# Two attention layers on eight cores: order of transposes, LUT chunks and the first rotary queries

### Which function is being tuned?

```python
x = L0_attn_x; xn = layernorm(x)                       # x: (4, 512, 256)
s = attention0(xn)   # 16 heads, latent queries/keys/values, rotary part, causal softmax
g = silu(experts(xn))   # top 2 of 7 experts, and a shared one
x = x + s * g
xn = layernorm(x)
s = attention1(xn)   # 16 heads, RMS norms of the latents, rotary part, causal softmax
w = lut[idx]; g = silu(down(silu(gate(xn)) * up(xn)))   # weights looked up in a table of 16
x = x + s * g

# each attention, for every head:
scores = q @ k.T * scale;  attn = softmax(where(causal, scores, -inf));  out = attn @ v
```

### Which lines change?

Four things are moved. (1) TensorE makes a head's first two transposes (of the head two back) one before each of the first two score tiles and the rest behind them; ScalarE copies these two ahead of the head's exponentials, and the rest behind the early ones. (2) The value product is put ahead of an even head's scores, and the product that spreads the inverse sums, with its copy, goes to the odd head before. (3) Layer 0's heads build 2 chunks (2 and 3, two leaves a head in heads 4 to 11) instead of 6; the experts take chunks 4 to 7, the stage between 8 and 9, the start of layer 1's heads 10 and 11; layer 1's heads build four, 12 to 15, each over three heads (3, 3 and 2 leaves) in heads 1 to 12, which built none. (4) The rotary part of the first pair's queries is multiplied and added on VectorE, three operations, instead of on GpSimd.

```diff
--- before.py
+++ after.py
@@ -61,8 +61,20 @@
 LUT_BITS = 4
 WORD = 4
 
-LUT_RAMP, LUT_HEADS0, LUT_EXPERTS, LUT_BETWEEN = (range(0, 2), range(14, 16)), range(2, 8), range(8, 12), range(12, 14)
+LUT_RAMP, LUT_EXPERTS, LUT_BETWEEN = (range(0, 2), range(10, 12)), range(4, 8), range(8, 10)
 LEFT, RIGHT, ALL_LEAVES = range(0, LUT_HALF // 2), range(LUT_HALF // 2, LUT_HALF), range(LUT_HALF)
+
+
+def by_head(first, chunks, head, heads):
+
+
+    share = -(-LUT_HALF // heads)
+    parts = {head + heads * n + i: (chunk, range(LUT_HALF)[share * i:share * (i + 1)])
+             for n, chunk in enumerate(range(first, first + chunks)) for i in range(heads)}
+    return parts, {head + heads * n + heads - 1: first + n for n in range(chunks)}
+
+
+LUT_HEADS = by_head(2, 2, 4, 4), by_head(12, 4, 1, 3)
 HALVES = 2
 
 
@@ -698,6 +710,7 @@
     TILES = len(SEES)
     EARLY = max(TILES - 1, 1)
     PARTS = range(TILES // 2), range(TILES // 2, TILES)
+    SOON = min(2, TILES)
     FIRST = tuple(min(i for i in range(TILES) if SEES[i] > j) for j in range(w.QT))
     BACK = 3
     KINDS_ROPED = ("rope", "key") if layer == 0 else ("rope",)
@@ -708,7 +721,7 @@
     at = offsets(PLAIN[layer])
 
 
-    chunk_of = {} if layer else dict(enumerate(LUT_HEADS0))
+    leaves_at, ends_at = LUT_HEADS[layer]
     with Stage(nc, f"{w.name}_hd{layer}") as k:
         starts = [sum(SEES[:i]) for i in range(TILES + 1)]
 
@@ -865,30 +878,30 @@
             for h in range(HEADS):
                 p, e = divmod(h, 2)
                 ahead = e == 0 and p + 1 < PAIRS
+                if e == 0 and p >= 2:
+                    values(p - 2)
                 for i in range(EARLY):
+                    if h >= 2 and i < SOON:
+                        turn(h - 2, i)
                     scores(h, i)
                 if e == 1 and folds and p + 2 < PAIRS:
                     fold(p + 2)
                 if ahead:
                     queries(p + 1)
-                if e == 0 and p >= 2:
-                    spread(p - 2)
-                    values(p - 2)
                 if h >= 2:
-                    for i in PARTS[0]:
+                    for i in range(SOON, TILES):
                         turn(h - 2, i)
+                if e == 1 and p >= 1:
+                    spread(p - 1)
                 if ahead and layer == 0:
                     keys(p + 1)
                 for i in range(EARLY, TILES):
                     scores(h, i)
                 if layer == 0 and h == HEADS - 3:
                     rest.tensor_probs(nc, pe)
-                if h >= 2:
-                    for n, i in enumerate(PARTS[1]):
-                        turn(h - 2, i)
-                        if layer == 0 and h >= HEADS - 2:
-                            rest.tensor_project(nc, pe, 2 * (h - HEADS + 2) + n)
-            spread(PAIRS - 2)
+                if layer == 0 and h >= HEADS - 2:
+                    for n in range(2):
+                        rest.tensor_project(nc, pe, 2 * (h - HEADS + 2) + n)
             values(PAIRS - 2)
             if layer == 0:
                 for m in range(DC):
@@ -947,27 +960,29 @@
                 lut_leaves(nc, act, g, lut, chunk)
             for h in range(HEADS):
                 p, e = divmod(h, 2)
+                if h >= 2:
+                    for i in range(SOON):
+                        copy_turned(h - 2, i)
                 for i in range(EARLY - 1):
                     exps(h, i)
                 if e == 0 and p + 1 < PAIRS:
                     queries(p + 1)
                 exps(h, EARLY - 1)
+                if layer == 0 and h == HEADS - 2:
+                    rest.scalar_weights(nc, act, 0)
+                if h >= 2:
+                    for i in range(SOON, TILES):
+                        copy_turned(h - 2, i)
                 if e == 1 and folds and p + 2 < PAIRS:
                     fold(p + 2)
-                if layer == 0 and h == HEADS - 2:
-                    rest.scalar_weights(nc, act, 0)
-                if e == 0 and p >= 2:
-                    copy_spread(p - 2)
-                if h >= 2:
-                    for i in range(TILES):
-                        copy_turned(h - 2, i)
+                if e == 1 and p >= 1:
+                    copy_spread(p - 1)
                 for i in range(EARLY, TILES):
                     exps(h, i)
-                if p in chunk_of:
-                    lut_leaves(nc, act, g, lut, chunk_of[p], (LEFT, RIGHT)[e])
+                if h in leaves_at:
+                    lut_leaves(nc, act, g, lut, *leaves_at[h])
                 if h == 3 and layer == 0:
                     router.scalar(nc, act)
-            copy_spread(PAIRS - 2)
             for i in range(TILES):
                 copy_turned(HEADS - 2, i)
             if layer == 0:
@@ -996,6 +1011,16 @@
                     wait(dve, s.rp_done, 2 * (r - 1))
                     nc.vector.tensor_tensor(RM[:, r % 2, 0:cols], src, cos, ALU.mult).then_inc(s.rp_read, 1)
                     nc.vector.stream_shuffle(RS[:, r % 2, 0:cols], src, SWAP).then_inc(s.rp_read, 1)
+                    if r == 0:
+                        first_queries()
+
+            def first_queries():
+
+                dve.wait_ge(s.rp_read, 2)
+                nc.vector.tensor_tensor(RS[:, 0, 0:NQ], RS[:, 0, 0:NQ], st.qsin, ALU.mult).then_inc(s.rp_mult, 1)
+                dve.wait_ge(s.rp_mult, 1)
+                for rows, q in ((slice(LAT, P), QE), (slice(0, LAT), QO)):
+                    nc.vector.tensor_tensor(q[rows, 0, :], RM[rows, 0, 0:NQ], RS[rows, 0, 0:NQ], ALU.add).then_inc(s.rp_done, 1)
 
             def maxes(h, i):
                 dve.wait_ge(s.s_ready, TILES * h + scored(i))
@@ -1024,11 +1049,10 @@
                     invert(h - 1)
                 if e == 1 and folds and p + 2 < PAIRS:
                     folds.vector(nc, dve, p + 2, p + 2 - FOLDED)
-                if e == 1:
-                    if p - 1 in chunk_of:
-                        lut_select_last(nc, dve, g, lut, chunk_of[p - 1])
-                    if layer == 0 and p in (0, 3):
-                        lut_prepare(nc, dve, g, lut, 1 + p // 3)
+                if h - 2 in ends_at:
+                    lut_select_last(nc, dve, g, lut, ends_at[h - 2])
+                if layer == 0 and h in (1, HEADS - 1):
+                    lut_prepare(nc, dve, g, lut, 1 + h // 2 // 7)
                 if e == 0 and p + 1 < PAIRS:
                     turns(p + 1)
                 for i in range(EARLY, TILES):
@@ -1044,8 +1068,8 @@
                         router.vector_probs(nc, dve)
                 if layer == 0 and h == HEADS - 3:
                     rest.vector_probs(nc, dve)
-                if e == 0 and p - 1 in chunk_of:
-                    lut_select_first(nc, dve, g, lut, chunk_of[p - 1])
+                if h - 1 in ends_at:
+                    lut_select_first(nc, dve, g, lut, ends_at[h - 1])
             invert(HEADS - 1)
             out_scale(PAIRS - 2)
             if layer == 0:
@@ -1060,6 +1084,8 @@
             def turns(p):
                 for i, kind in enumerate(KINDS_ROPED):
                     r = NK * p + i
+                    if r == 0:
+                        continue
                     cols, sin = (NQ, st.qsin) if kind == "rope" else (w.T, st.sin)
                     pool.wait_ge(s.rp_read, 2 * (r + 1))
                     wait(pool, s.rp_done, 2 * r)
```

### What did one profiled run look like?

One profiled execution on the slowest core, in us unless ns is written; L12 is line 12 of the kernel. 1 busy time (PEld: TensorE's weight loads), 2 busy tenths in 40 slices (PEclk: granted clock), 3 DMA queues, 4 the chain that ended last, 5 costly groups with the idle time before them and its releaser, 6 DMA issues. The chain is left out here.

```text
span 409.5 us, 5602 instructions; the slowest of 8 cores (398.9 to 409.5 us)
## 1 busy us (share of the span) xinstructions
PE 324.8 (79%) x1727; PEld 236.7 (58%) x1727; DVE 209.8 (51%) x477; ACT 241.1 (59%) x620; POOL 115.0 (28%) x108
## 2 busy tenths in 40 slices
PE   4674856897697799897977878876699999879993
PEld 4553544575475567786867757543455555645451
DVE  1538666568566722459999944346433333411111
ACT  3475457776878555786867555747666666752100
POOL 1024441632643522264633100202342222100000
PEclk9887787988988999999999996968999999999999
DMA  5630123105000022285516044000000000000001
GB/s 152 201 129 3 46 71 118 47 19 160 10 0 5 1 85 85 70 281 169 149 48 214 2 124 135 0 0 0 2 1 2 0 2 0 2 0 2 0 0 43
DMA packets 12690, 24.36 MB, mean 59 GB/s; under 512 B 2272, under 2 KB 6768, under 8 KB 12656
## 3 DMA queue, kind: packets, MB, share of 16 engines
q1 hardware_dynamic: 12656, 23.96, 18.8%
HBM read 23.55 MB, written 0.41 MB: 58 GB/s over the span
## 5 line engine op out<-in xcount | busy, mean ns | idle before, releaser
L930 ACT ACTIVATE first_hd_probs<-first_hd_s_ps,first_hd_negmax 128x128 f32<-128x128 f32 (+2 forms) x96 | 45.0, 470 | 37.3 <-DVE first_hd_negmax L1003 36.9
L329 ACT ACTIVATE first_all_lut_leaf<-first_all_lut_bits,first_all_lut_table,first_all_lut_steps 128x268 f32<-128x268 uint8 x112 | 58.7, 598 | 0.0
L1003 DVE TENSOR_REDUCE first_hd_negmax<-first_hd_s_ps 128x1 f32<-128x128 f32 (+2 forms) x96 | 37.3, 418 | 39.0 <-PE first_hd_s_ps L832 38.0
L840 PE MATMUL first_hd_t_ps<-first_all_identity,first_hd_probs 128*128 128x128 f32 x192 | 36.0, 285 | 24.4 <-ACT first_hd_probsT L937 17.5
L840 PEld LDWEIGHTS first_hd_t_ps<-first_all_identity,first_hd_probs 128*128 128x128 f32 x192 | 21.8, 142 | 40.3 <-issue 28.0
L1066 POOL TENSOR_TENSOR first_hd_RS<-first_hd_RS,first_at0i_sin 128x384 f32<-128x384 f32 x16 | 16.7, 1044 | 80.2 <-DVE first_hd_RS L998 80.1
L937 ACT ACTIVATE first_hd_probsT<-first_hd_t_ps 128x128 f32<-128x128 f32 (+2 forms) x48 | 17.3, 388 | 19.3 <-PE first_hd_t_ps L840 19.2
L937 ACT ACTIVATE first_probsT<-first_hd_t_ps 128x128 f32<-128x128 f32 (+2 forms) x48 | 17.0, 385 | 14.8 <-PE first_hd_t_ps L840 14.8
L1066 POOL TENSOR_TENSOR first_hd_RS<-first_hd_RS,first_loaded_ahead 128x384 f32<-128x384 f32 x8 | 8.0, 996 | 61.2 <-DVE first_hd_RS L998 61.2
L997 DVE TENSOR_TENSOR first_all_gate<-first_hd_fold_ps,first_at0i_cos 128x384 f32<-128x384 f32 x16 | 8.8, 552 | 27.6 <-PE first_hd_fold_ps L78 27.6
L831 PE MATMUL first_hd_s_ps<-first_at0i_KE,first_hd_QE 128*128 128x128 f32 (+2 forms) x48 | 18.1, 485 | 5.8 <-POOL first_at0i_KO L1071 4.5
(11 more groups left out here) (250 smaller groups left out, 849.3 us busy)
## 6 DMA issues: line engine op xcount, KB each, us to landing
first_weights_to_fold<-in_fold SPq DMA_DIRECT2D x8, 640.0 KB, 4.2
first_at0i_stage_fold<-in_fold SPq DMA_DIRECT2D x8, 448.0 KB, 3.9
first_all_lut_index<-in_index SPq DMA_DIRECT2D x4, 536.0 KB, 4.6
first_at_moe_raw_up<-in_w_up SPq DMA_DIRECT2D x8, 256.0 KB, 3.6
first_at_moe_raw_gate<-in_w_gate SPq DMA_DIRECT2D x8, 256.0 KB, 3.5
first_at_moe_raw_down<-in_w_down SPq DMA_DIRECT2D x8, 256.0 KB, 2.7
first_at0i_stage_plain<-in_plain SPq DMA_DIRECT2D x8, 192.0 KB, 3.8
first_plain<-in_plain SPq DMA_DIRECT2D x1, 1024.0 KB, 7.9
```

The source lines that it names most:

```text
L329: nc.scalar.activation(out, lut_bits(g, 0, chunk), ACT.Identity, bias=g["table"][:, 2 * i:2 * i + 1], scale=g["steps"][:, i:i + 1]).then_i ...
L840: mm = nc.tensor.transpose(t_ps[n % 2][:, j * P:(j + 1) * P], PR[:, h % BACK, starts[i] + j, :], ident[:])
L930: nc.scalar.activation(PR[:, h % BACK, starts[i]:starts[i + 1], :], score(h, i).rearrange("p (j n) -> p j n", j=SEES[i]), ACT.Exp, bias=NM ...
L1003: nc.vector.tensor_reduce(NM[:, h % BACK, i:i + 1], score(h, i), AX.X, ALU.max, negate=True).then_inc(s.max_done, 1)
```

### How fast was the old version?

| | before |
|---|---|
| median of 3 runs, us | 414.48 (413.04 to 415.82) |
| the profiled execution's own time, us | 411.69 |
| its span, slowest core (core 7), us | 409.5 |
| spans of cores 0 to 7, us | 402.1, 408.9, 401.4, 407.6, 400.7, 406.4, 398.9, 409.5 |
| core 7: PE busy, us (share) | 324.8 (79%) |
| core 7: ACT busy, us (share) | 241.1 (59%) |
| core 7: DVE busy, us (share) | 209.8 (51%) |
| core 7: POOL busy, us (share) | 115.0 (28%) |

### What was predicted before the run?

No engine is full in layer 0's heads, where ScalarE's list sets the pace; TensorE sets it in layer 1's. The terms -11 - 4 + 6 + 0 sum to -9 us, so 405.5 us, with 8 in 10 for 397 to 415 us.

### Did it help?

New time over old: 0.9931, so faster.

The changed kernel takes 409.75 us against 412.6 us (medians of 16 runs each); the ratio is 0.9931, with a 95% interval of 0.9908 to 0.9953. It is faster by 0.7%, where 9 us, or 2.2%, were forecast. Some executions of every kernel fall in a slower state, at a lower clock (one of these 16, at 426.03 us), and the ratios leave them out. Spans of cores 0 to 7 in the profiled execution: 395.7, 403.7, 400.1, 404.0, 398.3, 407.9, 398.0, 402.9 us.

A forecast was written before the change was run, and what follows sets the result against it.

The forecast's parts named there:

- the second term: Layer 0's heads, whole stage: early transposes and copies win back a quarter of TensorE's 14.9 us idle time, -4 us.
- The first term: Layer 0's heads: four chunks leave, 32 leaves or 19.2 us of ScalarE, a bit over half comes off: -11 us.
- The third term: Layer 1's heads: 19.2 us of leaves enter, ScalarE nearly as full as TensorE, exponentials late; a third charged: +6 us.
- The rival forecast of a slower kernel: Layer 0 gains only -4 us, layer 1's leaves cost +10 us: 420.5 us; slower by over 1% had chance 0.11.
- The first queries on VectorE: Little saved, since the first maxima stand behind the start's table chunks: 0.

### Why was the prediction wrong?

The forecast was 405.5 us, a gain of 9 us from 414.48; measured were 2.85 us (412.6 to 409.75). The direction was right, the size was less than half. Its sum had three terms: -11 us for the four table chunks that leave layer 0's heads, -4 us for the early transposes and copies, +6 us for the chunks in layer 1's heads.

**The main cause of the small gain: the reordering takes back most of what the moved chunks give.** With the chunks moved alone, in the old order and with the first queries left on GpSimd, the kernel took 402.32 us (ratio 0.9757, 0.9674 to 0.9840). The whole change takes 409.75 us (0.9931, 0.9908 to 0.9953), so the rest of it costs 7.4 us. With the new order and the chunks of before the kernel took 421.05 us (ratio 1.0208, 1.0123 to 1.0293), slower than before the change. The loss lies in the heads. The time up to layer 0's first score (35.0 and 34.4 us) and from its heads to layer 1's first score (116.7 and 115.3 us) is no longer in the whole change than with the chunks alone.

**The step that failed is the second term: that the early transposes and copies would win back 4 us, with nothing charged for what the new order does to layer 1.** The 4 us were a share of the 14.9 us in 80 in which TensorE stood idle ahead of transposes. On core 7 that idle time was 10.9 us with the chunks moved alone and 4.6 us in the whole change, and the 6.3 us were not gained: layer 0's heads took 112.9 and 113.4 us. With the chunks of before, the new order did not shorten the idle time (14.8 to 18.7 us on the odd cores, 14.9 to 17.3 before), and layer 0's heads took 137.8 us against 128.3. In layer 1 the heads took 90.9 us with the chunks alone and 98.1 us with the whole change. In place of -4 us stands +7.4 us.

**The mechanism of that loss, shown for layer 1.** The new order puts the last score tile of a head behind the third transpose and, in odd heads, the spread of the inverse sums. When TensorE made the last score tile first and nothing else was changed (in layer 0 its keys went with it), the kernel took 404.02 us (ratio 0.9805, 0.9755 to 0.9856), and layer 1's heads 92.1 us instead of 98.1. So its place costs 6.0 of the 7.2 us. The trace of the changed kernel shows how: the transpose waits for ScalarE's copies, which stand behind the leaves, and the leaves stand behind the last tile's exponential, a ring of leaves, copies, transpose, score, maximum, exponential. Two rivals fell. Leaving out four of VectorE's five predicated copies for layer 1's chunks left its heads at 98.4 us. Setting the same leaves one by one behind the exponentials, and not in a row, gave 96.7 us. A third, that ScalarE is simply full, does not fit the 404.02 us, which were reached with all its work in place.

**The clock is the smaller part of it.** Leaving out the first 20 us, layer 1's heads took 78.1 us on the odd cores in the changed kernel and 70.9 us with the chunks alone, at a mean granted clock of 0.97 (0.94 on core 5, 0.98 on the others) and 0.995 (0.98 on core 3, 1.00 on the others). If all of the time stretched with the clock, 0.025 of 78.1 us would be about 2 us of the 7.2, an estimate. The runs do not separate it further.

**What stays open.** The value product ahead of the scores, tried alone in the old order, made the kernel 5.4% slower (435.19 us, ratio 1.0536, 1.0476 to 1.0595), but there its copies come later than in the change; what it costs inside the change was not measured. Nor is the cause known of the 9.5 us that the new order costs layer 0's heads when these hold six chunks. Moving the last score tile did not help the odd cores there (116.3 us against 113.4).

**The first term was too small.** Layer 0's heads fell by 15.4 us on the odd cores with the chunks alone (128.3 to 112.9), not by 11. The forecast took a bit over half of 19.2 us of ScalarE, 32 leaves at 600 ns. That counts overlaps twice, as four leaves in a row took 2.10 us; ScalarE's busy time in layer 0's heads fell by 16.2 us on core 7 (82.4 to 66.2). So nearly all of the leaves' own time came off. The clock is not the whole reason: on core 7 it rose from 0.86 to 0.91 over these heads, but on core 3 it was 0.90 and 0.89, and the heads there still took 14.0 us less (127.9 to 113.9). It fits with the leaves standing in a ring of waits in layer 0 too, which no run shows.

**That layer 0 as a whole came out as forecast was luck.** The first two terms make -15 us, and its heads fell by 14.9 us (128.3 to 113.4). But the chunks gave 15.4 us of it, and the early transposes and copies gave none.

**The third term was about right for the old order and wrong for the new one.** +6 us were charged for leaves in layer 1; in the old order they cost 5.1 us (85.8 to 90.9), in the new one 10.9 us (87.2 to 98.1). Its reason, ScalarE nearly as full as TensorE, did not hold: on core 7 of the changed kernel ScalarE is busy 69.98 us of 98, TensorE 80.32. The rival forecast of a slower kernel had +10 us here, because the leaves stand ahead of the next head's copies. That is one link of the ring above; the last score tile behind the third transpose was missing in it, and its -4 us for layer 0 was far off.

**The first queries on VectorE**, charged at 0, show no gain. Layer 1's first maxima start at once behind the start's last predicated copy, at 286.24 us in the kernel before and at 268.39 in the changed one (core 7), as was argued. Behind them TensorE waits for an exponential, 2.47 us before and 4.47 us in the changed kernel, and in the first 20 us of layer 1's heads the clock is 0.91 before, 0.86 with the chunks alone and 0.83 in the changed kernel. This part was not run alone, so whether it costs something there is open.

**A leaf's price held**: 600 ns before, 598 ns after. The Trainium skill, "ScalarE: Activation LUTs", section "What ACT_TABLE_LOAD costs", gives 186 ns + 0.833 ns per element, 93 ns more for each operand that is a pointer, and an overlap of 93 ns between successive ones. With two pointers and 268 elements that is an estimate of 595 ns by the page, and the trace agrees: 598 ns for one, 1.10 us for a row of two.

### What carries over to other kernels?

Idle time before an instruction is not a gain that only waits to be taken; look at what stands behind it in the same engine's list. Here an order that took 6.3 us of such idle time out of 80 gave layer 0 nothing and cost layer 1 7.2 us. Work that starts the chain for other engines (here scores) is better not put behind work that waits for one of them (here a transpose that needs a bank that ScalarE empties), least of all when that engine has filler work (here the leaves). And a change of several parts is worth timing one part at a time: here one part alone was 2.4% faster, and the whole change 0.7%.

### What did the runs show of the hardware?

The granted clock fell after a short hole. In the changed kernel's layer 1, on core 7 (stretch, length, busy us of PE, PEld, DVE, ACT and POOL with their instructions, granted clock, DMA share and GB/s):

```profile
326.00:328.00 2.00, 2.00 (x14) 1.27 (x12) 2.00 (x6) 1.15 (x4) 0.95 (x1) 1.00 0.00 0
328.00:330.00 2.00, 0.00 (x0) 0.03 (x1) 2.00 (x3) 2.00 (x7) 1.85 (x3) 1.00 0.00 0
330.00:332.00 2.00, 2.00 (x17) 1.37 (x18) 1.97 (x7) 1.49 (x7) 0.92 (x1) 0.85 0.00 0
332.00:334.00 2.00, 2.00 (x7) 0.63 (x7) 0.65 (x2) 0.78 (x2) 0.00 (x0) 0.50 0.00 0
334.00:336.00 2.00, 2.00 (x17) 1.37 (x14) 0.00 (x0) 1.88 (x6) 0.00 (x0) 0.80 0.00 0
336.00:338.00 2.00, 2.00 (x9) 1.26 (x8) 0.70 (x3) 0.90 (x4) 0.00 (x0) 1.00 0.02 4
```

TensorE was busy up to 328 us, idle for the 2.0 us in which ScalarE made three leaves, and busy again; then its clock fell from 1.00 to 0.50, its lower level of 1.2 GHz, and was back at 1.00 from 336 us on. The two matmuls of the last score tile (128x384) took 1.54 us there and 0.91 us elsewhere in the same kernel. The Trainium skill, "TensorE: Matmul & The Clock Gate", section "What's actually happening", describes such a gate with a half-rate level of 1.2 GHz and a full one of 2.4 GHz, set by how busy the engine has lately been; the trace agrees on both levels. Not every such hole brings a fall. Before the third transpose of an odd head TensorE of the same core also stood idle for 2.00 us up to 283.73, 295.42 and 318.31 us, waiting for the same copies:

```profile
318.31 0.52 PE L853 MATMUL first_hd_t_ps<-first_all_identity,first_hd_probs 128*128 128x128 f32 x3 [2.00 <-ACT first_probsT L950]
...
330.00 0.52 PE L853 MATMUL first_hd_t_ps<-first_all_identity,first_hd_probs 128*128 128x128 f32 x3 [2.00 <-ACT first_probsT L950]
```

Behind those three the clock stayed at 1.00, so the length of the hole alone does not decide it. The longest fall on this core came at the start of layer 1's heads: TensorE waited 4.47 us, up to 271.00 us, and from 270 to 276 us the clock was 0.50. Over layer 1's heads the granted clock on core 7 averaged 0.98 before and 0.95 after.
